# A graph layer on one core: no picked tile in the last iteration, the last inverse roots on GpSimd, and another order of the last two blocks

## The chip, the cores and the metric

The program runs on one core of a Trainium2 chip. The metric is the device time of one execution in microseconds. The kernel before took a median of 521.21 us in 3 runs (520.07 to 522.27). Engines go by the names of the profile: PE is the matrix engine, DVE the vector engine, ACT the scalar engine, POOL is GpSimd, SP issues most of the DMAs.

## The reference

One layer of a graph network with a residual and a layer norm: 3125 nodes with 128 features, 53125 edges sorted by their target node, 64 features on each edge.

```
h_src, h_dst = x[src], x[dst]
messages   = silu(concat(h_src, h_dst, edge) @ W1 + b1) @ W2 + b2
aggregated = segment_sum(messages, dst) / clip(count, 1)
gate       = sigmoid(concat(x, aggregated) @ Wg + bg)
transform  = tanh(concat(x, aggregated) @ Wt + bt)
updated    = gate * x + (1 - gate) * transform
y          = x + layernorm(updated, 1e-5) * gamma + beta
out        = layernorm(y, 1e-5)
```

Each node row needs two inverse roots, one for each layer norm.

## The kernel before, in words

**Staging.** The products of all nodes with the source part and the target part of W1 are made once at the start and stored as two tables in memory. Then 26 iterations run over the edges, 0 to 25, called `FINAL` for the last. An iteration has 4 groups (`NG`, j = 0 to 3) of 4 tiles (`GT`) of 128 edges. The text writes (25,2) for group 2 of iteration 25.

**One group.** SP loads target numbers, edge features and a window of the target table. ACT makes the one-hot rows of the targets (L563, L566). PE multiplies edge features and window into `pre` (L729, the "pre products"). The source rows come in one of two ways. POOL gathers them, one indirect DMA for each tile (L463), and DVE adds them to `pre` (L1076, the "row add"). Or, for the last tile of groups 1 and 3 (`PICKED`), they are picked: DVE compares the source numbers with all node numbers (L1084, five instructions), and PE multiplies the result with the table, held in SBUF in three bf16 parts: 25 blocks times 3 parts, 75 matmuls (L744), 36 of them right behind the pre products and 39 two groups later. ACT makes the silu (L581) and two copies of counts (L584, L586), PE sums over targets (L783, L787), and DVE adds the sums to the node table `aggcnt` (L1096, the "window add").

**The node stage.** Nodes stand in 25 blocks of 128. A block is done two to three iterations after its edges: DVE prepares its counts (L944 to L949), ACT copies its sums (L545), PE makes the products `px` (x, then bias: L701 to L709) and `pa` (sums: L719), ACT copies `px` (L551), DVE makes the gate sum (L970, L975), ACT the tanh (L557), DVE the mix and its moments (L985 to L998), the norms and the output. Both inverse roots come from one chain on DVE, `rsqrt_pair`: a bit trick and three Newton steps on a 128x2 tile, eleven instructions (L1004 to L1015), one root for the inner norm of block b and one for the outer norm of block b - 1. The last block's outer norm has a chain of its own, `norm_one` (L1047 to L1057, eight instructions).

**Order.** Each engine has an instruction stream written out by hand. Iterations 0 to 4 stand in line, 5 to 24 are a hardware loop, 25 stands in line. Engines wait on semaphores. After iteration 25 the streams close the last two blocks: 23 (`LAST - 1`) and 24 (`ENDING`). On DVE this is `close_last`. On ACT the last silu, then the tanh of block 23, then copies and tanh of block 24 follow each other. A gather for group (i,j) is issued when the row add of (i-1,j) is done, so POOL works an iteration ahead.

Of the kernel before, what the change touches and what calls it, by code (L numbers as in the profile page):

```python
# [6 lines left out]
ALU = mybir.AluOpType  # L7
# [8 lines left out]
P = 128  # L16
# [14 lines left out]
PICKED = (1, 3)  # L31
PIECES = 3
# [11 lines left out]
def gnn_kernel(nc, x, xT, src_pt, dst_pt, dst_flat, base_tab, open_tab, efT,  # L44
# [27 lines left out]
    with ExitStack() as ctx:  # L72
# [100 lines left out]
        rstd_one = sb("rstd_one", [P, 1])  # L173
        oblk = sb("oblk", [P, D])
# [78 lines left out]
        added = sem("added")  # L253
        passed = sem("passed")
# [37 lines left out]

        def take_waits(eng):


            eng.sem_inc(passed, 1)
# [18 lines left out]
        def run_iterations(eng, body, between={}):  # L315
# [45 lines left out]
        def _(sp):  # L361
# [18 lines left out]
            def load_sources(i, j):  # L380

                q = PICKED.index(j)
                if not (isinstance(i, int) and i == 1):
                    take_waits(sp)
                    sp.wait_ge(pick_ready[q], i - 1)
# [12 lines left out]
            def body(i):  # L398
                for j in range(NG):
                    if not first(i):  # L400
                        sp.wait_ge(pre_done, i * NG + (j - NG + 1))
                    if not first(i) and j + 1 in PICKED:
                        load_sources(i, j + 1)
# [33 lines left out]
        def _(pool):  # L437
# [13 lines left out]
            def body(i):  # L451
                if first(i):
                    return
                for j in range(NG):
# [7 lines left out]
                    for c in range(gathers(j)):  # L462
# [25 lines left out]
        def _(act):  # L488
# [127 lines left out]
            with act.If(bad_v == 0):  # L616
# [8 lines left out]
                stage_tanh(*in_turn(LAST - 1))  # L625
# [33 lines left out]
        def _(pe):  # L659
# [62 lines left out]
            def pre_products(i, j):  # L722
# [5 lines left out]
                for c in range(GT):  # L728
                    mm = nc.tensor.matmul(pre[j][:, c * D:(c + 1) * D], lhsT=lhs[:, j, c * P:(c + 1) * P],  # L729
                                          rhs=win[:, j, :], start=True, stop=not (c == PC and j in PICKED))  # L730
                if j in PICKED:
                    if isinstance(i, int) and i == 1:
                        for k in range(PIECES):
                            pe.wait_ge(part_ready[k], 1)
                    pe.wait_ge(pick_ready[PICKED.index(j)], i)
# [56 lines left out]
            def body(i):  # L792
                for j in range(NG):
# [4 lines left out]
                    if near(i, j, 1) and (j + 1) % NG in PICKED and not first(near(i, j, 1)[0]):  # L798
# [7 lines left out]
            with pe.If(bad_v == 0):  # L806
# [45 lines left out]
        def _(dve):  # L852
# [4 lines left out]
            nc.vector.memset(mvs[:, :, :], 1.0).then_inc(prep, 1)  # L857
            nc.vector.memset(aggcnt[:, 1, :], 0.0).then_inc(zero_ready, 1)
# [67 lines left out]
            NEWTON = 3  # L926
            AT_MOM1 = 4
            AT_RSTD = AT_MOM1 + 2
# [326 lines left out]
```

## Time and profile before

| | us |
|---|---|
| median of 3 runs | 521.21 |
| profiled execution | 519.81 |
| its span | 518.0 |
| PE busy | 486.8 (94%) |
| DVE busy | 408.8 (79%) |
| POOL busy | 355.0 (69%) |
| ACT busy | 309.1 (60%) |
| matmuls of picking (L744) | 3750 |
| gathers in the iterations (L463) | 350 |

The profile comes from one execution. The span is the time from its first to its last recorded work; the execution's own time is 1.8 us longer. A matmul's weight load (PEld) overlaps the matmul before it. In a timeline the column "idle before" gives how long the engine stood before the row and what released it.

### The profile page before, as it was taken

What the parts mean: (1) busy time and instruction counts of PE and PEld (TensorE: products, weight loads), DVE (VectorE), ACT (ScalarE), POOL (GpSimd) and SP (SyncE); (2) the same over time, 40 slices, a digit from 0 to 9 for tenths busy, and PEclk for the clock granted to TensorE, in tenths of its full rate; (3) what the DMA queues carried; (4) which work ended last, traced back from release to release, by engine and by line L of the source; (5) the groups of instructions that cost most, each with busy time, mean ns of one, the idle gap of its engine ahead of it and who ended that gap; (6) DMA issues with size and microseconds to landing.
All of it is one profiled execution on the core that took longest, in us unless ns stands there. A gap on an engine that the chain in (4) does not pass through costs nothing.

```text
span 518.0 us, 19288 instructions
## 1 busy us (share of the span) xinstructions
PE 486.8 (94%) x5946; PEld 461.5 (89%) x5946; DVE 408.8 (79%) x1297; ACT 309.1 (60%) x806; POOL 355.0 (69%) x372
## 2 busy tenths in 40 slices
PE   5877999999999999999999999999999999999960
PEld 5866999999999999999999999999999999999950
DVE  8764475877888888888888888888888888788876
ACT  3646566667466566656666665666666566666520
POOL 5685767777767777777777777777777777777400
PEclk9998999999999999999999999999999999999995
DMA  7955354554644454554445545444554554454300
GB/s 225 310 155 159 98 127 128 133 131 123 151 117 129 128 138 122 129 147 123 127 126 141 137 120 144 126 124 123 142 135 122 140 136 119 120 158 118 85 7 14
DMA packets 64599, 67.80 MB, mean 131 GB/s; under 512 B 20102, under 2 KB 44637, under 8 KB 64573
## 3 DMA queue, kind: packets, MB, share of 16 engines
q1 hardware_dynamic: 47453, 40.04, 27.5%
q0 software_dynamic: 11712, 24.01, 19.0%
q10 hardware_dynamic: 5408, 3.42, 2.4%
q8 instruction: 13, 0.21, 0.2%
q14 instruction: 13, 0.11, 0.1%
HBM read 62.53 MB, written 4.89 MB: 130 GB/s over the span
## 4 chain that ended last, share of the span: by engine, by line
PE 88%; DMA 4%; DVE 4%; SPq 2%; issue 1%; ACT 0%; DVEq 0%
PE pre L744 41%; PE pre L729 20%; PE pagg L783 17%; PE pagg L787 3%; PE pna L719 3%; DMA w1d<-in_W 2%; PE pnx L701 2%; DMA win<-pdst_d 1%; DMA src_d<-src 1%; PE pre L671 1%; SPq L365 1%; PE pnx L708 0%; PE pre L772 0%; DVE yst L1013 0%; DVE ysq L1011 0%
## 5 line engine op out<-in xcount | busy, mean ns | idle before, releaser
L463 POOL DMA_INDIRECT gath<-psrc_d,idx x350 | 338.8, 968 | 123.3 <-issue 88.5
L744 PE MATMUL pre<-parts,pick 128*128 128x128 bf16 x3750 | 226.0, 219 | 0.0
L744 PEld LDWEIGHTS pre<-parts,pick 128*128 128x128 bf16 x3750 | 215.7, 98 | 5.2
L581 ACT ACTIVATE h<-pre 128x512 f32<-128x512 f32 x104 | 61.7, 593 | 146.6 <-DVE pre L1076 142.3
L729 PE MATMUL pre<-win,lhs 128*128 128x128 f32 x800 | 114.3, 286 | 2.9 <-issue 2.9
L783 PE MATMUL pagg<-onehot,h 128*128 128x64 f32 x832 | 109.0, 274 | 0.7 <-issue 0.7
L1084 DVE TENSOR_TENSOR pick<-srcb,node_ids 128x640 bf16<-128x640 uint16 x250 | 107.2, 493 | 0.7
L783 PEld LDWEIGHTS pagg<-onehot,h 128*128 128x128 f32 x832 | 101.9, 193 | 3.6 <-issue 2.5
L729 PEld LDWEIGHTS pre<-win,lhs 128*128 128x128 f32 x800 | 97.7, 193 | 5.5 <-issue 3.0
L1076 DVE TENSOR_TENSOR pre<-pre,gath 128x512 f32<-128x512 f32 x100 | 62.7, 627 | 18.8 <-PE pre L744 10.4
L563 ACT ACTIVATE lhs<-dstb,base_col 64x512 f32<-64x512 int32 x104 | 74.0, 711 | 5.1 <-DMA lhs<-in_efT 4.5
L566 ACT ACTIVATE lhs<-lhs 64x512 f32<-64x512 f32 x104 | 65.2, 627 | 3.3
L1069 DVE TENSOR_TENSOR onehot<-iota_f,rel 128x256 f32<-128x256 f32 x104 | 44.2, 425 | 19.4 <-issue 17.2
L1096 DVE TENSOR_TENSOR aggcnt<-aggcnt,pagg 128x128 f32 x104 | 29.4, 283 | 29.3 <-PE pagg L787 28.8
L586 ACT ACTIVATE cnt_use<-cnt_use,cnt_win 64x1 bf16<-64x1 bf16 x104 | 30.4, 292 | 3.4
L787 PE MATMUL pagg<-ident,cnt_use 64*128 64x64 bf16 x208 | 23.8, 195 | 0.0
L584 ACT ACTIVATE cnt_use<-cnt_win 64x1 bf16<-64x1 f32 x104 | 21.1, 203 | 2.6
L572 ACT ACTIVATE idx<-src_i 128x4 int32 (+1 forms) x96 | 19.3, 202 | 2.8 <-issue 1.0
L444 POOL DMA_INDIRECT gath<-in_x,src_i x16 | 15.7, 980 | 7.3 <-issue 4.6
L566 ACT ACTIVATION_READ_ACCUMULATOR lhs<-lhs 64x1 f32 x104 | 19.0, 183 | 0.0
L787 PEld LDWEIGHTS pagg<-ident,cnt_use 64*128 64x128 bf16 x208 | 11.6, 95 | 7.0
L719 PE MATMUL pna<-w2a,ablk 128*128 128x256 f32 x48 | 16.7, 429 | 0.0
(134 smaller groups left out, 341.7 us busy)
## 6 DMA issues: line engine op xcount, KB each, us to landing
dstb<-in_dst_flat SPq DMA_DIRECT2D x100, 128.0 KB
lhs<-in_efT SPq DMA_DIRECT2D x100, 128.0 KB
gath<-psrc_d,idx POOLq DMA_INDIRECT x350
win<-pdst_d SPq DMA_DIRECT2D x104, 32.0 KB
srcb<-src_d SPq DMA_DIRECT2D x50, 32.0 KB
xT_blk<-in_xT SPq DMA_DIRECT2D x25, 64.0 KB, 2.1
x_all<-in_x SPq DMA_DIRECT2D x25, 64.0 KB, 4.4
xT_all<-in_xT SPq DMA_DIRECT2D x6, 256.0 KB, 5.6
```

Of the source, the lines that this page charges most:

```text
L463: nc.gpsimd.indirect_dma_start(out=gath[:, j, c, :], out_offset=None, in_=psrc_d, in_offset=bass.IndirectOffsetOnAxis(ap=idx[:, j, c:c + 1 ...
L563: nc.scalar.activation(lhs[DE:P, j, :], dstb[DE:P, j, :], ACT.Abs, bias=base_col[DE:P, bass.ds(i * NG + j, 1)]).then_inc(away_ready, 1)
L566: nc.scalar.activation(lhs[DE:P, j, :], lhs[DE:P, j, :], ACT.Relu, bias=1.0, scale=-1.0, accum_out=cnt_win[DE:P, j:j + 1]).then_inc(ohT_re ...
L581: nc.scalar.activation(h[:, j, :, :], pre[j][:, :].rearrange("p (c f) -> p c f", f=D), ACT.Silu).then_inc(h_ready, 1)
L719: nc.tensor.matmul(pa[s][:, 0:2 * D], lhsT=ablk[s][:, :], rhs=w2a[:, :], start=True, stop=True).then_inc(node_mm, 1)
L729: mm = nc.tensor.matmul(pre[j][:, c * D:(c + 1) * D], lhsT=lhs[:, j, c * P:(c + 1) * P], rhs=win[:, j, :], start=True, stop=not (c == PC a ...
L744: mm = nc.tensor.matmul(pre[j][:, PC * D:(PC + 1) * D], lhsT=pick[PICKED.index(j)][:, b, :], rhs=parts[:, k, b, :], start=False, stop=(b = ...
L783: nc.tensor.matmul(pagg[j % SUMS][:, 0:WIN], lhsT=h[:, j, c, :], rhs=onehot[:, j, c, :], start=(c == 0), stop=(c == GT - 1))
L787: mm = nc.tensor.matmul(pagg[j % SUMS][:, WIN:2 * WIN], lhsT=cnt_use[DE:P, j, k:k + 1].to_broadcast([WIN, P]), rhs=ident16[DE:P, DE:P], st ...
L1069: nc.vector.tensor_tensor(onehot[:, j, :, :], i0, r0, ALU.is_equal).then_inc(oh_ready, 1)
L1076: nc.vector.tensor_tensor(z, z, gath[:, j, 0:gathers(j), :], ALU.add).then_inc(sum_done, 1)
L1084: pk = nc.vector.tensor_tensor(pick[q][:, b0:b0 + SPAN, :], srcb[q][:, :].rearrange("p (a e) -> p a e", a=1) .to_broadcast([P, SPAN, P]), ...
```

## The change

- A tile is picked only from iteration 1 on, as before, and no longer in iteration 25: `is_picked(i, j)` replaces the test on j alone. In iteration 25 POOL gathers four tiles in every group, and DVE adds four. The picking of that iteration goes: its source loads on SP, its comparisons on DVE (which stood in iteration 24), its matmuls on PE.
- So that (25,j) can be told apart where work runs ahead, iteration 24 leaves the loop and stands in line.
- In the closing of the last two blocks the chains of Newton steps go. DVE adds epsilon to a variance (`add_eps`), POOL raises it to the power of -0.5 (`root`, four times), DVE goes on with the result. The chain stays in the loop.
- The closing's order: on ACT the tanh of block 23 stands ahead of the last silu; on PE the sum product of block 24 ahead of its bias product; on DVE the gate sum of block 23 ahead of the last row add, its scaling ahead of the last window add, and the outer norm's moments of block 23 ahead of the gate sum of block 24.

```diff
         def take_waits(eng):
 
...
-            with eng.Fori(LAG + 3, FINAL) as i:
+            with eng.Fori(LAG + 3, FINAL - 1) as i:
                 body(i)
+            body(FINAL - 1)
             body(FINAL)
 
-        def gathers(j):
-
-            return GT - 1 if j in PICKED else GT
+        def is_picked(i, j):
+
+            return j in PICKED and (not isinstance(i, int) or i >= OPENING and i != FINAL)
+
+        def gathers(i, j):
+
+            return PC if is_picked(i, j) else GT
 
         def gathered(i, j):
 
-            return 16 * GT + i * (16 * gathers(j))
+            if j not in PICKED:
+                return i * (16 * GT) + 16 * GT
+            if isinstance(i, int):
+                return 16 * sum(gathers(k, j) for k in range(i + 1))
+            return i * (16 * PC) + 16 * (OPENING * GT - (OPENING - 1) * PC)
...
+            def root(k, y):
+
+                n = 1 if k else 2
+                nc.gpsimd.tensor_tensor(y, var_eps[k][:, 0:n], power[:, 0:n], ALU.pow).then_inc(root_ready, 1)
+
             with pool.If(bad_v == 0):
                 run_iterations(pool, body)
+                pool.wait_ge(power_ready, 1)
+                pool.wait_ge(chain[0], CLOSING + AT_RSTD + 1)
+                root(0, rstd[:, :])
+                pool.wait_ge(chain[0], CLOSING + CHAIN - ROOT + 1)
+                root(1, rstd_out[:, :])
+                pool.wait_ge(chain[1], AT_RSTD + 1)
+                root(2, rstd_end[:, :])
+                pool.wait_ge(chain[1], CHAIN - ROOT + 1)
+                root(3, rstd_one[:, :])
             with pool.Else():
                 pool.wait_ge(pdst_out, 16 * len(STORES))
 
...
                         stage_xg(*in_turn(closed(i)))
+                        stage_tanh(*in_turn(LAST - 1))
                         silu(i, j)
                         break
                     silu(i, j)
@@ -622,7 +664,6 @@
                 act.wait_ge(rest_ready, 1)
                 nc.scalar.activation(parts[:, 1, :, :], rest, ACT.Copy).then_inc(part_ready[1], 1)
                 run_iterations(act, body, {1: halve, 2: keep_fold})
-                stage_tanh(*in_turn(LAST - 1))
                 act.wait_ge(added, ITERS * NG)
                 stage_copy(*ENDING)
                 stage_xg(*ENDING)
...
                 node_agg(*in_turn(LAST - 1))
                 agg_products(FINAL, NG - 1)
+                node_agg(*ENDING)
                 node_bias(*ENDING)
-                node_agg(*ENDING)
             with pe.Else():
                 pe.wait_ge(pdst_sb, NCH)
                 fold()
...
-                after(s, m, AT_APPLY, per)
+            def add_eps(k, var, s, n):
+
+                after(s, 0, n, CHAIN)
+                nc.vector.tensor_scalar(var_eps[k][:, 0:(1 if k else 2)], var, EPS, None, ALU.add).then_inc(chain[s], 1)
+
+            def scale_in(b, s, m, per=CHAIN, less=0):
...
@@ -1142,27 +1193,34 @@
                 dve.wait_ge(added, FINAL * NG + CLOSE)
                 count_rows(*in_turn(LAST - 1))
                 moments_out(*in_turn(LAST - 2), mvs[:, 1, :])
+                gate_sum(*in_turn(LAST - 1))
                 add_rows(FINAL, NG - 1)
                 base = load_base(dve, FINAL, NG - 1)
-                gate_sum(*in_turn(LAST - 1))
                 mix_in(*in_turn(LAST - 1))
+                add_eps(0, mvs[:, :, 1], 0, CLOSING + AT_RSTD)
+                scale_in(*in_turn(LAST - 1), less=ROOT)
                 add_window(FINAL, NG - 1, base)
                 dve.wait_ge(added, ITERS * NG)
                 count_rows(*ENDING)
-                rsqrt_pair(0, LAST - 1)
+                dve.wait_ge(root_ready, 1)
+                norm_out(LAST - 2, 0, mvs[:, 1, 0:1], rstd[:, 1:2])
+                dve.wait_ge(out_ready, LAST - 1)
+                norm_in(*in_turn(LAST - 1), less=ROOT)
+                moments_out(*in_turn(LAST - 1), mv_out[:, :], less=ROOT)
+                add_eps(1, mv_out[:, 1:2], 0, CLOSING + CHAIN - ROOT)
                 gate_sum(*ENDING)
-                after(0, LAST - 1, AT_APPLY, CHAIN)
-                norm_out(LAST - 2, 0, mvs[:, 1, 0:1], rstd[:, 1:2])
-                norm_in(*in_turn(LAST - 1))
-                moments_out(*in_turn(LAST - 1), mvs[:, 1, :])
-                mix_in(*ENDING)
-                after(0, LAST - 1, CHAIN, CHAIN)
-                rsqrt_pair(LAST_S, 0)
-                norm_in(*ENDING)
-                after(LAST_S, 0, AT_APPLY, CHAIN)
-                norm_out(LAST - 1, 0, mvs[:, 1, 0:1], rstd[:, 1:2])
-                moments_out(*ENDING, mv_one[:, :])
-                norm_one(*ENDING, CHAIN_ONE)
+                shift_x(*ENDING)
+                mix_in(*ENDING, shift=False)
+                add_eps(2, mvs[:, 0, 1:2], LAST_S, AT_RSTD)
+                scale_in(*ENDING, less=ROOT)
+                dve.wait_ge(root_ready, 2)
+                norm_out(LAST - 1, 0, mv_out[:, 0:1], rstd_out[:, :])
+                dve.wait_ge(root_ready, 3)
+                norm_in(*ENDING, less=ROOT, y=rstd_end[:, :])
+                moments_out(*ENDING, mv_one[:, :], less=ROOT)
+                add_eps(3, mv_one[:, 1:2], LAST_S, CHAIN - ROOT)
+                dve.wait_ge(root_ready, 4)
+                norm_out(LAST, LAST_S, mv_one[:, 0:1], rstd_one[:, :])
 
             with dve.If(bad_v == 0):
                 prepare(0, 0)
```

On PE, in the last iteration. Before, from the sum product of a finished block (`pna`) on; L744 are the picks, L729 the pre products, L783 and L787 the sums:

```order
L719 MATMUL pna<-w2a,ablk 128x256
L744 MATMUL pre<-parts,pick 128x128 x39
L729 MATMUL pre<-win,lhs 128x128 x4
L783 MATMUL pagg<-onehot,h 128x64 x4
L787 MATMUL pagg<-ident,cnt_use 128x64 x2
L729 MATMUL pre<-win,lhs 128x128 x4
L744 MATMUL pre<-parts,pick 128x128 x36
L783 MATMUL pagg<-onehot,h 128x64 x4
L787 MATMUL pagg<-ident,cnt_use 128x64 x2
L744 MATMUL pre<-parts,pick 128x128 x39
```

Now, from the same place (L760 is the sum product, L770 the pre products, L824 and L828 the sums):

```order
L760 MATMUL pna<-w2a,ablk 128x256
L770 MATMUL pre<-win,lhs 128x128 x4
L824 MATMUL pagg<-onehot,h 128x64 x4
L828 MATMUL pagg<-ident,cnt_use 128x64 x2
L770 MATMUL pre<-win,lhs 128x128 x4
L824 MATMUL pagg<-onehot,h 128x64 x4
L828 MATMUL pagg<-ident,cnt_use 128x64 x2
```

The three groups of picks are gone from between the products and the sums; a fourth, of 36, stood one group earlier.

On DVE, around block 23's mix, before the last window add. Before:

```order
L1076 TENSOR_TENSOR pre<-pre,gath 128x384
L342 TENSOR_LOAD base_i
L342 ISA x2
L970 RECIPROCAL rcp<-pnx 128x1
L975 SCALAR_TENSOR_TENSOR gt<-pna,rcp,xg 128x256
L985 TENSOR_TENSOR diff<-x_all,th 128x128
L986 TENSOR_TENSOR xb<-x_all,beta_bc 128x128
L988 SCALAR_TENSOR_TENSOR mix<-th,diff 128x128
L991 SCALAR_TENSOR_TENSOR upd<-mix,th 128x128
L994 BN_STATS stats<-upd 128x6
L998 BN_AGGR mvs<-stats 128x2
L1096 ISA
```

Now:

```order
L1005 RECIPROCAL rcp<-pnx 128x1
L1010 SCALAR_TENSOR_TENSOR gt<-pna,rcp,xg 128x256
L1126 TENSOR_TENSOR pre<-pre,gath 128x512
L369 TENSOR_LOAD base_i
L369 ISA x2
L1026 TENSOR_TENSOR diff<-x_all,th 128x128
L1018 TENSOR_TENSOR xb<-x_all,beta_bc 128x128
L1030 SCALAR_TENSOR_TENSOR mix<-th,diff 128x128
L1033 SCALAR_TENSOR_TENSOR upd<-mix,th 128x128
L1036 BN_STATS stats<-upd 128x6
L1040 BN_AGGR mvs<-stats 128x2
L1063 TENSOR_SCALAR var_eps<-mvs 128x2
```

The gate sum (`gt`) has moved ahead of the row add, which now takes 512 columns, and an epsilon add follows the moments.

On DVE, the very end of the program, the last block's outer norm. Before:

```order
L1040 TENSOR_SCALAR oblk_end<-ysum,mvs,rstd 128x128
L1030 BN_STATS stats<-ysum 128x6
L1034 BN_AGGR mv_one<-stats 128x2
L1047 TENSOR_SCALAR nhv_one<-mv_one 128x1
L1049 TENSOR_SCALAR yi_one<-nhv_one 128x1
L1054 SCALAR_TENSOR_TENSOR yst_one<-yi_one,nhv_one 128x1
L1057 SCALAR_TENSOR_TENSOR rstd_one<-yst_one,yi_one 128x1
L1054 SCALAR_TENSOR_TENSOR yst_one<-rstd_one,nhv_one 128x1
L1057 SCALAR_TENSOR_TENSOR rstd_one<-yst_one,rstd_one 128x1
L1054 SCALAR_TENSOR_TENSOR yst_one<-rstd_one,nhv_one 128x1
L1057 SCALAR_TENSOR_TENSOR rstd_one<-yst_one,rstd_one 128x1
L1040 TENSOR_SCALAR oblk_end<-ysum,mv_one,rstd_one 128x128
```

Now, from the epsilon add for the last block's inner norm on:

```order
L1063 TENSOR_SCALAR var_eps<-mvs 128x1
L1068 SCALAR_TENSOR_TENSOR scaled<-upd,mvs,gamma_bc 128x128
L1090 TENSOR_SCALAR oblk_end<-ysum,mv_out,rstd_out 128x128
L1074 SCALAR_TENSOR_TENSOR ysum<-scaled,rstd_end,xb 128x128
L1080 BN_STATS stats<-ysum 128x6
L1084 BN_AGGR mv_one<-stats 128x2
L1063 TENSOR_SCALAR var_eps<-mv_one 128x1
L1090 TENSOR_SCALAR oblk_end<-ysum,mv_one,rstd_one 128x128
```

Eight small instructions are replaced by one epsilon add and a wait for POOL; the same happens ahead of `ysum`, where the scaling and the output of block 23 (`oblk_end` from `mv_out`) now stand between add and use.

## Rows read from the trace of the kernel before

**Rows 1.** The page's chain of waits, shares of the span by engine.
```profile
PE 88%; DMA 4%; DVE 4%; SPq 2%; issue 1%; ACT 0%; DVEq 0%
```

**Rows 2.** Stretches: from:to, length, busy us of engines, clock, DMA share, GB/s.
```profile
464.38:482.44 18.06, 18.06 (x232) 17.16 (x229) 14.97 (x50) 11.56 (x32) 13.30 (x14) 1.00 0.50 131
```

**Rows 3.** Chain of waits in order of time, iteration 25: start, us, what.
```profile
480.59 2.01 PE pre L744 x36
...
484.94 2.18 PE pre L744 x39
```

**Rows 4.** Timeline of PE, the end: start, us, instruction, [idle before, releaser].
```profile
479.27 0.23 PE L787 MATMUL pagg<-ident,cnt_use 64*128 64x64 bf16 x2
...
498.41 0.27 PE L708 MATMUL pnx<-biasw,cblk 128*128 128x256 bf16 x1 [1.23 <-DVE cblk L949]
...
500.00 1.08 PE L783 MATMUL pagg<-onehot,h 128*128 128x64 f32 x8 [0.35 <-issue]
...
503.75 0.27 PE L708 MATMUL pre<-biasw,cblk 128*128 128x256 bf16 x1 [2.50 <-DVE cblk L949]
```

**Rows 5.** Timeline of DVE, iterations 24 and 25.
```profile
480.99 0.28 DVE L1096 TENSOR_TENSOR aggcnt<-aggcnt,pagg 128x128 f32 x1
...
482.41 2.14 DVE L1084 TENSOR_TENSOR pick<-srcb,node_ids 128x640 bf16<-128x640 uint16 x5
...
485.17 0.70 DVE L1076 TENSOR_TENSOR pre<-pre,gath 128x512 f32<-128x512 f32 x1
...
487.15 0.57 DVE L1076 TENSOR_TENSOR pre<-pre,gath 128x384 f32<-128x384 f32 x1
...
489.20 0.29 DVE L1096 TENSOR_TENSOR aggcnt<-aggcnt,pagg 128x128 f32 x1 [0.96 <-PE pagg L787]
...
493.35 0.29 DVE L1096 TENSOR_TENSOR aggcnt<-aggcnt,pagg 128x128 f32 x1 [1.40 <-PE pagg L787]
```

**Rows 6.** Timeline of DVE, the closing.
```profile
502.49 0.29 DVE L1096 TENSOR_TENSOR aggcnt<-aggcnt,pagg 128x128 f32 x1
...
509.40 0.17 DVE L1004 TENSOR_SCALAR nhv<-mvs 128x2 f32<-128x2 f32 x1
...
511.57 0.35 DVE L1021 SCALAR_TENSOR_TENSOR scaled<-upd,mvs,gamma_bc 128x128 f32<-128x128 f32 x1
...
513.01 0.15 DVE L1047 TENSOR_SCALAR nhv_one<-mv_one 128x1 f32<-128x1 f32 x1
...
514.74 0.34 DVE L1040 TENSOR_SCALAR oblk_end<-ysum,mv_one,rstd_one 128x128 f32<-128x128 f32 x1
```

**Rows 7.** Timeline of ACT, the tanh of blocks 22 and 24.
```profile
488.44 0.42 ACT L557 ACTIVATE th<-gt 128x256 f32<-128x256 f32 x1
...
506.39 0.42 ACT L557 ACTIVATE th<-gt 128x256 f32<-128x256 f32 x1 [1.95 <-DVE gt L975]
```

**Rows 8.** POOL: rows of its timeline, then the gathers' group.
```profile
1.02 0.12 POOL L439 IOTA node_i<- 128x1 int32 x1
3.88 1.51 POOL L444 DMA_INDIRECT gath<-in_x,src_i  x1 [2.74 <-DMA src_i<-in_src_pt]
...
26.75 3.60 POOL L463 DMA_INDIRECT gath<-psrc_d,idx  x1 [0.30 <-issue]
...
485.28 0.95 POOL L463 DMA_INDIRECT gath<-psrc_d,idx  x1 [0.30 <-issue]
...
L463 POOL DMA_INDIRECT gath<-psrc_d,idx x350 | 338.8, 968 | 123.3 <-issue 88.5
```

**Rows 9.** DMA issues: tensors, queue, kind, count, KB each, us to landing.
```profile
x_all<-in_x SPq DMA_DIRECT2D x25, 64.0 KB, 4.4
```

**Rows 10.** PE before a fall of the clock, and stretches with the clock (columns as above).
```profile
44.14 1.98 PE L729 MATMUL pre<-win,lhs 128*128 128x128 f32 x8 [2.90 <-issue]
...
44.50:45.00 0.50, 0.50 (x4) 0.50 (x4) 0.00 (x0) 0.44 (x3) 0.50 (x1) 0.50 0.96 134
...
505.00:505.50 0.50, 0.00 (x0) 0.00 (x0) 0.42 (x3) 0.00 (x0) 0.00 (x0) 0.51 0.00 0
```

More of the change, by code:

```diff
@@ L31 @@
 PICKED = (1, 3)
+OPENING = 1
 PIECES = 3
@@ L173, in gnn_kernel @@
         rstd_one = sb("rstd_one", [P, 1])
+        mv_out = sb("mv_out", [P, 2])
+        rstd_out = sb("rstd_out", [P, 1])
+        rstd_end = sb("rstd_end", [P, 1])
+        var_eps = [sb(f"var_eps{k}", [P, 2]) for k in range(4)]
+        power = sb("power", [P, 2])
         oblk = sb("oblk", [P, D])
@@ L253, in gnn_kernel @@
         added = sem("added")
+        root_ready = sem("root_ready")
+        power_ready = sem("power_ready")
         passed = sem("passed")
@@ L291, in gnn_kernel @@
         ENDING = (LAST, LAST_S, 0)
+        NEWTON = 3
+        AT_MOM1 = 4
+        AT_RSTD = AT_MOM1 + 2
+        AT_APPLY = AT_RSTD + 2 + 3 * NEWTON
+        AT_MOM2 = AT_APPLY + 2
+        CHAIN = AT_MOM2 + 2
+        CHAIN_ONE = CHAIN + 2 + 2 * NEWTON
+        ROOT = 1 + 3 * NEWTON
+        CLOSING = (LAST - 1) * CHAIN
         def take_waits(eng):
@@ L382, in load_sources @@
                 q = PICKED.index(j)
-                if not (isinstance(i, int) and i == 1):
+                if not (isinstance(i, int) and i == OPENING):
                     take_waits(sp)
-                    sp.wait_ge(pick_ready[q], i - 1)
+                    sp.wait_ge(pick_ready[q], i - OPENING)
                 sp.dma_start(srcb[q][:, :],
@@ L401, in body @@
                         sp.wait_ge(pre_done, i * NG + (j - NG + 1))
-                    if not first(i) and j + 1 in PICKED:
+                    if is_picked(i, j + 1):
                         load_sources(i, j + 1)
@@ L461, in body @@
                         take_waits(pool)
-                    for c in range(gathers(j)):
+                    for c in range(gathers(i, j)):
                         nc.gpsimd.indirect_dma_start(
@@ L729, in pre_products @@
                     mm = nc.tensor.matmul(pre[j][:, c * D:(c + 1) * D], lhsT=lhs[:, j, c * P:(c + 1) * P],
-                                          rhs=win[:, j, :], start=True, stop=not (c == PC and j in PICKED))
-                if j in PICKED:
-                    if isinstance(i, int) and i == 1:
+                                          rhs=win[:, j, :], start=True, stop=not (c == PC and is_picked(i, j)))
+                if is_picked(i, j):
+                    if isinstance(i, int) and i == OPENING:
                         for k in range(PIECES):
                             pe.wait_ge(part_ready[k], 1)
-                    pe.wait_ge(pick_ready[PICKED.index(j)], i)
+                    pe.wait_ge(pick_ready[PICKED.index(j)], i - (OPENING - 1))
                     picked_rows(j, 0, HALF)
@@ L797, in body @@
                         node_agg(*in_turn(closed(i, 1)))
-                    if near(i, j, 1) and (j + 1) % NG in PICKED and not first(near(i, j, 1)[0]):
+                    if near(i, j, 1) and is_picked(*near(i, j, 1)):
                         picked_rows((j + 1) % NG, HALF, NB).then_inc(pre_done, 1)
@@ L857, in _ @@
             nc.vector.memset(mvs[:, :, :], 1.0).then_inc(prep, 1)
+            nc.vector.memset(power[:, :], -0.5).then_inc(power_ready, 1)
             nc.vector.memset(aggcnt[:, 1, :], 0.0).then_inc(zero_ready, 1)
@@ L983, in mix_in @@
                     dve.wait_ge(bc_in, 32)
+                nc.vector.tensor_tensor(xb[s][:, :], x_all[:, bass.ds(b, 1), :].rearrange("p a f -> p (a f)"),
+                                        beta_bc[:, :], ALU.add).then_inc(chain[s], 1)
+            def mix_in(b, s, m, per=CHAIN, shift=True):
+                dve.wait_ge(th_ready, b + 1)
+                dve.wait_ge(blk_in[s], m * 32 + 32)
                 xv = x_all[:, bass.ds(b, 1), :].rearrange("p a f -> p (a f)")
                 nc.vector.tensor_tensor(diff[s][:, :], xv, th[s][:, D:2 * D], ALU.subtract).then_inc(chain[s], 1)
-                nc.vector.tensor_tensor(xb[s][:, :], xv, beta_bc[:, :], ALU.add).then_inc(chain[s], 1)
-                after(s, m, 2, per)
+                if shift:
+                    shift_x(b, s, m)
+                after(s, m, 2 if shift else 3, per)
                 nc.vector.scalar_tensor_tensor(out=mix[s][:, :], in0=th[s][:, 0:D], scalar=1.0, in1=diff[s][:, :],
@@ L1126, in body @@
                         count_rows(*in_turn(closed(i)))
-                    if j in PICKED and near(i, j, NG):
+                    if near(i, j, NG) and is_picked(*near(i, j, NG)):
                         pick_sources(*near(i, j, NG))
```

31 lines of the change are left out of this document (13 added, 18 removed).

## The prediction

> **What bounds the kernel now.** I read the page's chain of waits first: PE holds 88% of it [rows 1]. Then the stretches: an iteration of the steady state, 464.38 to 482.44, has PE busy for the whole of its 18.06 us, DVE for 14.97, ACT for 11.56, POOL for 13.30 [rows 2]. So up to the last iteration the time is PE's order of work, and a change there is worth what it takes from PE, until another engine is late. Then the timelines of the end. Names: (25,2) is group 2 of iteration 25, the last; "the window add" is the DVE add that puts a group's sums into the node table (L1096). Up to (25,1) DVE waits for PE: 1.40 us before the window add at 493.35 [rows 5]. After it the waits turn round: PE stands 1.23 us and 2.50 us for DVE's counts [rows 4]. From the last window add at 502.49 to the end of the last output at 514.74 + 0.34 = 515.08 [rows 6] nothing but the node stage of the last two blocks runs, 12.6 us, nearly all of it one DVE instruction after another.
>
> **Step 1: the last iteration picks nothing.** PE loses 36 and 39 picking matmuls, twice: 2.01 + 2.18 us on the chain [rows 3], together 8.38 us. DVE loses two times five pick comparisons, 2.14 us each time (the second is at 482.41, [rows 5]); both sit in iteration 24, one ahead. SP loses two small loads. POOL gains two gathers, ACT nothing. The two row adds that now take four tiles instead of three cost 0.13 us more each, 0.70 against 0.57 (485.17 and 487.15, [rows 5]).
>
> Not all 8.38 us arrive, because DVE is late next. I walk from the last point that stays: PE's sums of (24,2) end at 479.27 + 0.23 = 479.50 [rows 4], since iteration 24 still picks.
> - DVE's window add and counts after them take 480.99 to 482.41, 1.4 us; without the first pick group DVE is early enough to start at once, so they end at 480.9. From 482.41 to 485.17 there are 2.76 us, less the pick's 2.14: the row add of (25,0) starts at 481.6 instead of 485.17 [rows 5].
> - From there DVE's own work up to the window add of (25,1) is 493.35 - 485.17 = 8.18 us, less its waits for PE of 0.96 and 1.40: 5.82, plus 0.13 [rows 5]. That gives 487.55.
> - On the way DVE needs the tanh of block 22. It ended at 488.86, 2.99 us after the row add of (25,0) [rows 7]; now 482.3 + 2.99 = 485.3, and DVE is there at about 485.0: 0.3 us of wait. The window add of (25,1) starts at 487.9 instead of 493.35, 5.45 us earlier.
> - From here to the last window add (9.14 us) the order is the old one, DVE's reciprocal-root chain, counts, the node products, tanh, the mix. Added on DVE: 0.13 for the row add of (25,3), and an epsilon add and the scaling of block 23, together some 0.47. On ACT the tanh of block 23 now stands ahead of the silu of (25,3); queued behind it are that silu, the counts' copies and with them PE's last sums. The row add that the silu needs comes after the gate sum anyway, and DVE's mix covers the sums. The last window add moves by 5.45 - 0.6 = 4.85 us.
>
> The gathers. POOL needs 0.94 + 0.30 us for each; the last now starts at 485.28 [rows 8], two more would put it at 487.8 and its end at 488.7. A landing time of a gather isn't in any row; a 64 KB load of as many rows lands in 4.4 us [rows 9], and zero is the other end, so the data of (25,3) are there between 488.7 and 493.1, against a row add at about 495. For (25,2), whose last gather ends at 483.7, the need is at 486.8: with 4.4 us, DVE would wait 1.3 us there. I take half, 2.2 us, which is hidden in both places.
>
> **Step 2: roots by POOL, and the order.** Old stretch: 12.6 us. Out go two chains of eleven tiny DVE instructions, 509.40 to 511.57 (2.17 us; the first a little shorter), and one of eight, 513.01 to 514.74 (1.73) [rows 6]: 6.0 us. In come three epsilon adds, 0.17 each by the like of 509.40 and a little between, 0.2: +0.6. The norm of block 23 used to cover the tanh of block 24; now it runs before that gate sum, and the tanh is bare: 0.42 [rows 7] and two hand-overs of 0.04, +0.5. Under this wait goes the x + beta add, -0.2 (an estimate: the window add of as many elements takes 0.29, some of it overlapped). The scaling of block 23 is done before the window add, -0.35; the scaling of block 24 (0.35) and the output of block 23 (0.34 as for 514.74, 0.3 with its overlap) lie in the wait for a root [rows 6]. Waiting for the output of block 22 before its source is overwritten, and the new dependences, +0.2. So 12.6 - 6.0 + 0.6 + 0.5 - 0.2 - 0.35 - 0.35 - 0.3 + 0.2 = 6.7 us plus two bare roots. The other two roots are covered: the first by scaling, window add and counts (about 1.5 us), the second by the gate, tanh and mix of block 24.
>
> What a root L costs no row shows. From below: a POOL instruction on one column, 0.12 us, and two hand-overs of 0.1, 0.3 us. From above: the longest POOL row, 3.60, and the same, 3.8. The nearest row in kind is the usual gather, 0.94, the one POOL instruction here that is a routine over 128 rows [rows 8]; L = 1.15. Then the end takes 6.7 + 2.3 = 9.0 us instead of 12.6, 3.6 us less.
>
> A first call can be dearer: the first gather took 1.51 us against 0.94 [rows 8], and 0.57 more on the first root would still lie under its 1.5 us of cover, or nearly. The Trainium skill (GPSIMD Engine Reference, Instruction dispatch) says that the first call of a freshly loaded kernel costs about 6 us more, which no profile row marks; by that, as an estimate, the first root would be some 5.6 us late and the saving 2.8.
>
> **Sum.** 4.85 + 3.6 = 8.4 us. The profiled execution took 519.81 us (span 518.0), so 511.4; the median before, 521.21, is 1.4 above that execution, and I carry the difference to it: 512.8 us.
>
> **Rivals.**
> 1. The clock falls. PE was idle for 2.90 us before 44.14, and the granted clock went from 1.00 to 0.50 there; it did so again at 505.0, after little work [rows 10]. Both levels then are 2.4 and 1.2 GHz. In the new end PE has nothing from about 490.0 (sums of (25,2), x product) to 493.1 (counts of block 23), 3.1 us. At half clock the products of the two blocks (498.41 to 500.00 less 0.35 idle: 1.24 us) and the last sums (1.08 us) take twice as long [rows 4]; 0.3 of that DVE's mix covers: +2.0, 514.8 us. Against it: the idle 2.50 us before 503.75 [rows 4] were over before it fell. The Trainium skill (TensorE: Matmul & The Clock Gate, Part 1) says that the gate follows how busy PE has been and runs on its own time, so one execution may show it and the next not; the rows agree as far as they go.
> 2. Slow roots. L = 2 costs 2 x 0.85 on the bare ones and 0.5 on the first: 515.0; L = 3, 518.
> 3. The picks' whole 8.38 us arrive, because DVE's waits hide more than I counted: the last window add moves 7.8 us, the sum is 11.4, 509.8. For it: DVE's busy share of 83% in the steady state; against it, the walk above.
> 4. Slower. The roots alone can do it. With L over 1.5 the first is bare too: 8.4 = 2(L - 1.15) + (L - 1.5) gives L = 4.1. From there on the kernel is slower; at L = 5 it takes 524. For it: POOL rows of 3.60 exist, and a power is a routine, not an adder; against it, such rows are rare (the mean of the 350 gathers is 0.968, [rows 8]).
> That the change doesn't do what it says I exclude: the order of PE has no picks left there, POOL has 30 gathers in line and four powers.
>
> **Chances.** Forecast 0.43; clock 0.25; slow roots 0.15; all of the picks 0.07; slower 0.04; late gathers or another small loss 0.06, near 514. What can be told from no change is 0.5%, 2.6 us, so from 518.6 down it is faster: all of the forecast, the clock, the picks and the small losses, and 0.11 of the slow roots, 0.92; the same 0.04, slower 0.04. The range: the best case is L = 0.3, 1.3 better (the two covered pieces become bare) or rival 3, 509.8; upward the clock with L = 2 gives 517. So 509.8 to 517.0.
>
> **What would show it.** Right: no picks after iteration 24; DVE's last window add near 497.7; POOL's powers about 1 us from the epsilon add to the next DVE instruction; last output done near 506.7. Wrong: DVE waiting for a gather before a row add of iteration 25; a granted clock of 0.5 before the last sums; a power of 2 us or more; or PE still the last releaser before the window add of (25,2).

## The result, and the profile after

Seven runs of each kernel on one chip gave 515.83 us after (513.94 to 517.76) against 520.08 before (518.39 to 522.66): ratio 0.9906, 95% interval 0.9882 to 0.9931. The change makes the kernel 0.9% faster. The forecast was 512.8 us; the saving is 4.25 us where the sum gave 8.4.

The profiled execution took 516.41 us, span 514.5 (before 519.81 and 518.0). The page's chain of waits, shares of the span by engine, looks as in [rows 1]; TensorE's order of work still bounds the body:

```profile
PE 89%; DMA 4%; SPq 2%; DVE 2%; issue 2%; ACT 0%; POOL 0%; DVEq 0%; POOLq 0%
```

The walk of the prediction had its anchor at the end of PE's sums of (24,2), 479.50 before. After, they end at 481.33 + 0.23 = 481.56, here 2.06 us later. That delay arises in the first 54 us, far ahead of the rows that the change alters. The timeline of PE from there to the end, answering [rows 4] (start, us, instruction, in brackets the idle time before and what ended it):

```profile
481.33 0.23 PE L828 MATMUL pagg<-ident,cnt_use 64*128 64x64 bf16 x2
...
490.58 1.08 PE L824 MATMUL pagg<-onehot,h 128*128 128x64 f32 x8 [1.15 <-DVE onehot L1119]
...
495.31 0.37 PE L749 MATMUL pnx<-biasw,cblk 128*128 128x256 bf16 x1 [2.68 <-DVE cblk L984]
...
495.55 1.20 PE L742 MATMUL pre<-wx,xT_blk 128*128 128x256 f32 x2
496.54 1.06 PE L760 MATMUL pna<-w2a,ablk 128*128 128x256 f32 x2
499.51 1.94 PE L824 MATMUL pagg<-onehot,h 128*128 128x64 f32 x8 [1.91 <-issue]
```

No picks (L785) stand there any more, and PE waits 2.68 us for the counts of block 23. But the same eight sums take 1.08 us at 490.58 and 1.94 at 499.51. The stretches say why (from:to, length, busy us and count of PE, PEld, DVE, ACT, POOL, granted clock, DMA share, GB/s): the clock fell to its lower level, 1.2 GHz, at about 492.1, while PE was at work, and stayed.

```profile
491.50:492.00 0.50, 0.50 (x5) 0.38 (x5) 0.41 (x3) 0.00 (x0) 0.01 (x1) 1.00 0.04 16
492.00:492.50 0.50, 0.50 (x2) 0.05 (x1) 0.41 (x3) 0.00 (x0) 0.00 (x0) 0.64 0.35 49
500.00:502.00 2.00, 1.67 (x9) 1.39 (x8) 0.93 (x5) 0.00 (x0) 0.83 (x1) 0.50 0.00 0
```

DVE's timeline from the last iteration to the end, answering [rows 5, 6] (L1146 is the window add, L1126 the row add, L1063 the epsilon add, L1090 the output):

```profile
487.65 0.29 DVE L1026 TENSOR_TENSOR diff<-x_all,th 128x128 f32<-128x128 f32 x1 [0.25 <-ACT th L598]
...
490.18 0.28 DVE L1146 TENSOR_TENSOR aggcnt<-aggcnt,pagg 128x128 f32 x1
...
497.69 0.48 DVE L1010 SCALAR_TENSOR_TENSOR gt<-pna,rcp,xg 128x256 f32<-128x256 f32 x1 [1.38 <-PE pna L760]
498.10 0.69 DVE L1126 TENSOR_TENSOR pre<-pre,gath 128x512 f32<-128x512 f32 x1
...
501.81 0.29 DVE L1146 TENSOR_TENSOR aggcnt<-aggcnt,pagg 128x128 f32 x1 [0.97 <-PE pagg L828]
...
508.96 0.15 DVE L1063 TENSOR_SCALAR var_eps<-mv_one 128x1 f32<-128x1 f32 x1
509.77 0.35 DVE L1090 TENSOR_SCALAR oblk_end<-ysum,mv_one,rstd_one 128x128 f32<-128x128 f32 x1 [0.66 <-POOL rstd_one L498]
```

No row add waits for a gather; the last gather started at 490.56 and the last row add at 498.10. What DVE waits for are two products of PE at the lower clock, 1.38 and 0.97 us. The roots on POOL, answering [rows 8]:

```profile
500.61 0.83 POOL L498 TENSOR_TENSOR rstd<-var_eps,power 128x2 f32<-128x2 f32 x1 [9.10 <-DVE var_eps L1063]
504.49 0.56 POOL L498 TENSOR_TENSOR rstd_out<-var_eps,power 128x1 f32<-128x1 f32 x1 [3.05 <-DVE var_eps L1063]
507.37 0.62 POOL L498 TENSOR_TENSOR rstd_end<-var_eps,power 128x1 f32<-128x1 f32 x1 [2.32 <-DVE var_eps L1063]
509.19 0.54 POOL L498 TENSOR_TENSOR rstd_one<-var_eps,power 128x1 f32<-128x1 f32 x1 [1.20 <-DVE var_eps L1063]
```

Between the profiled executions, from one point to the next:

| from | to | before | after | gain |
|---|---|---|---|---|
| program's start | PE sums of (24,2) end | 479.50 | 481.56 | -2.06 |
| there | window add (25,1) | 13.85 | 8.62 | 5.23 |
| there | last window add (25,3) | 9.14 | 11.63 | -2.49 |
| there | last output ends | 12.59 | 8.31 | 4.28 |
| there | end of the span | 2.92 | 4.38 | -1.46 |
| around the span | | 1.81 | 1.91 | -0.10 |

The sum is 3.40, the difference of 519.81 and 516.41. Two rows were not in the forecast: 2.49 us lost ahead of the last window add (0.6 was), and 1.46 us behind the last output, where the only thing the program still has to do is to store it and to leave.

### The profile page after: what moved, and what is told of

Its sections match the earlier page's. It is cut to its first block, busy times and chain, and to the rows that moved or that the text cites. A ratio compares the mean times of both kernels' runs of the same rounds, so it can differ in the third digit from the quotient of the medians.

```text
span 514.5 us, 18836 instructions
## 1 busy us (share of the span) xinstructions
PE 482.9 (94%) x5796; PEld 456.6 (89%) x5796; DVE 399.6 (78%) x1262; ACT 309.0 (60%) x806; POOL 369.1 (72%) x378
## 4 chain that ended last, share of the span: by engine, by line
PE 89%; DMA 4%; SPq 2%; DVE 2%; issue 2%; ACT 0%; POOL 0%; DVEq 0%; POOLq 0%
PE pre L785 40%; PE pre L770 20%; PE pagg L824 18%; PE pagg L828 3%; PE pna L760 3%; DMA w1d<-in_W 2%; PE pnx L742 2%; PE pre L712 1%; DMA win<-pdst_d 1%; DMA src_d<-src 1%; SPq L392 1%; PE pnx L749 1%; SPq L369 0%; PE pre L760 0%; PE pre L813 0%
## 5 line engine op out<-in xcount | busy, mean ns | idle before, releaser
L490 POOL DMA_INDIRECT gath<-psrc_d,idx x352 | 349.8, 994 | 117.2 <-issue 107.4
L785 PE MATMUL pre<-parts,pick 128*128 128x128 bf16 x3600 | 217.3, 219 | 0.0
L785 PEld LDWEIGHTS pre<-parts,pick 128*128 128x128 bf16 x3600 | 207.4, 98 | 5.1
L770 PE MATMUL pre<-win,lhs 128*128 128x128 f32 x800 | 115.2, 288 | 3.1 <-issue 3.1
L824 PE MATMUL pagg<-onehot,h 128*128 128x64 f32 x832 | 109.8, 276 | 3.3 <-issue 2.2
L824 PEld LDWEIGHTS pagg<-onehot,h 128*128 128x128 f32 x832 | 102.7, 194 | 6.2 <-issue 3.8
L770 PEld LDWEIGHTS pre<-win,lhs 128*128 128x128 f32 x800 | 98.7, 194 | 5.8 <-issue 3.2
L1134 DVE TENSOR_TENSOR pick<-srcb,node_ids 128x640 bf16<-128x640 uint16 x240 | 101.7, 488 | 0.7
L1126 DVE TENSOR_TENSOR pre<-pre,gath 128x512 f32<-128x512 f32 x100 | 62.9, 629 | 18.7 <-PE pre L785 10.6
L1146 DVE TENSOR_TENSOR aggcnt<-aggcnt,pagg 128x128 f32 x104 | 29.4, 283 | 33.2 <-PE pagg L828 31.5
L828 PE MATMUL pagg<-ident,cnt_use 64*128 64x64 bf16 x208 | 23.9, 196 | 0.0
L828 PEld LDWEIGHTS pagg<-ident,cnt_use 64*128 64x128 bf16 x208 | 11.6, 95 | 7.1
L760 PE MATMUL pna<-w2a,ablk 128*128 128x256 f32 x48 | 17.1, 439 | 0.0
```

Source lines behind the costliest of these rows:

```text
L490: nc.gpsimd.indirect_dma_start(out=gath[:, j, c, :], out_offset=None, in_=psrc_d, in_offset=bass.IndirectOffsetOnAxis(ap=idx[:, j, c:c + 1 ...
L760: nc.tensor.matmul(pa[s][:, 0:2 * D], lhsT=ablk[s][:, :], rhs=w2a[:, :], start=True, stop=True).then_inc(node_mm, 1)
L785: mm = nc.tensor.matmul(pre[j][:, PC * D:(PC + 1) * D], lhsT=pick[PICKED.index(j)][:, b, :], rhs=parts[:, k, b, :], start=False, stop=(b = ...
L824: nc.tensor.matmul(pagg[j % SUMS][:, 0:WIN], lhsT=h[:, j, c, :], rhs=onehot[:, j, c, :], start=(c == 0), stop=(c == GT - 1))
L828: mm = nc.tensor.matmul(pagg[j % SUMS][:, WIN:2 * WIN], lhsT=cnt_use[DE:P, j, k:k + 1].to_broadcast([WIN, P]), rhs=ident16[DE:P, DE:P], st ...
L1126: nc.vector.tensor_tensor(z, z, gath[:, j, 0:gathers(i, j), :], ALU.add).then_inc(sum_done, 1)
```

## Experiments

Each kernel was timed in five rounds against the kernel before on the same chip. "Engine time" is, in a profile, the stretch from the end of PE's sums of (24,2) to the end of the last output (before 35.58 us, after 28.56); "tail" is from there to the end of the span. This takes the start out of the comparison: the sums of (24,2) end anywhere from 477.7 to 483.4 us in these profiles (unpick_two, which changes the work ahead of them, left aside).

| kernel | median us (range, runs) | ratio (95%) | engine time | tail |
|---|---|---|---|---|
| after_again | 515.82 (513.11 to 517.07, 6) | 0.9900 (0.9870 to 0.9931) | 28.66 | 4.4 |
| picks_only | 514.51 (514.25 to 519.34, 6) | 0.9904 (0.9871 to 0.9936) | 31.24 | 2.8 |
| roots_only | 518.88 (517.46 to 521.57, 12) | 0.9979 (0.9961 to 0.9998) | 31.64 | 4.1 |
| warm | 513.55 (512.25 to 515.48, 6) | 0.9868 (0.9842 to 0.9894) | 27.05 | 4.3 |
| late_pool | 522.23 (520.21 to 525.35, 12) | 1.0042 (1.0014 to 1.0071) | 35.59 | 5.2 |
| newton_last | 512.77 (510.49 to 516.25, 6) | 0.9872 (0.9828 to 0.9915) | 27.58 | 2.9 |
| warm_start | 512.18 (510.70 to 513.06, 6) | 0.9841 (0.9805 to 0.9876) | 26.48 | 4.4 |
| best | 510.48 (509.63 to 513.23, 6) | 0.9810 (0.9786 to 0.9834) | 27.39 | 2.9 |
| unpick_two | 513.40 (512.28 to 514.03, 6) | 0.9872 (0.9849 to 0.9895) | | 2.8 |

### The two halves apart: after_again, picks_only, roots_only

after_again is the changed kernel once more. picks_only has the old roots and order; roots_only picks in the last iteration:

```diff
-            return j in PICKED and (not isinstance(i, int) or i >= OPENING and i != FINAL)
+            return j in PICKED and (not isinstance(i, int) or i >= OPENING)
```

> The changed kernel once more, for its spread and a second trace, on one chip with the three below. Theory 1 (clock): the last iteration leaves PE so little work that its clock falls there in most executions; expected a granted clock of 0.5 at the sums of (25,3), the last window add about 20 us after PE's sums of (24,2), total about 4.9 us under the kernel before. Theory 2 (DVE and hand-overs): the clock does not decide; an execution with the clock at 1.00 through the end would show the same 20 us. Also open: the first trace ended 4.4 us after the last output on DVE, before it was 2.9; if that belongs to the change it is there again.

> Only the first part: no picks in iteration 25, Newton roots and the old closing order. Theory 1: the last window add moves as in the changed kernel, 2.7 us with a fallen clock, 5.3 us without (there is no epsilon add and scaling ahead of it), and the 12.6 us after it stay: total 2.7 to 5.3 us under before, near 3. Theory 2: 5 us whatever the clock. If PE's picks arrived whole, 8.4.

> Only the second part: roots by POOL and the new closing order, iteration 25 picks as before. PE is busy up to the last iteration's end, so the clock should hold up to the last sums. The last window add comes about 0.5 us later than before (epsilon add, scaling), the stretch after it takes 8.3 us instead of 12.6: total 3.8 us under before by both theories. Together with the first part, theory 1 expects the two to add up within 1 us; a root costs 0.65 to 0.75 us from epsilon add to use.

after_again shows the marks of the change again: the clock at 0.50 from 491.5 on, the last window add 20.34 us behind the sums of (24,2), a tail of 4.4 us.

In engine time the picks alone save 35.58 - 31.24 = 4.34 us, the roots alone 3.94, together 8.28; both at once only 7.0. picks_only missed its number: theory 1 had 2.7 us with a fallen clock, and the last window add moved 4.31 (18.68 behind the anchor instead of 22.99) although the clock fell there too, at 494.9, ahead of the products of both blocks and of the last sums. The DVE rows of picks_only show the difference (L1117 is the row add, L1001 the gate sum, L1137 the window add):

```profile
497.52 0.68 DVE L1117 TENSOR_TENSOR pre<-pre,gath 128x512 f32<-128x512 f32 x1
...
499.59 0.48 DVE L1001 SCALAR_TENSOR_TENSOR gt<-pna,rcp,xg 128x256 f32<-128x256 f32 x1 [1.26 <-PE pna L751]
...
502.12 0.29 DVE L1137 TENSOR_TENSOR aggcnt<-aggcnt,pagg 128x128 f32 x1
```

In the old order the row add of (25,3), which the last sums need, does not wait for the slow sum product of block 23. In the new order it stands behind the gate sum and waits with it (497.69 and 498.10 above), and the last sums come later by that. So the low clock costs most of its price only together with the new order. This is read from the rows; no run has the old order with the new roots.

The runs are less sharp. picks_only (0.9904) can't be told from the whole change (0.9900), and four of its six runs lie at 514.3 to 514.6, two at 518.9 and 519.3. roots_only saves 1.1 us by the medians (519.96 before), not 3.94. Part of what is missing shows in the tail: the kernels with the last root on POOL need 4.1 to 4.4 us from the last output to the end, those without 2.8 to 2.9. That would leave a saving of some 2.7 us; why the medians show only 1.1 isn't explained (see the end of the next section).

### The clock at the end: warm

Idle matmuls into an unused bank hold PE's activity up where it waits in the end, 36 ahead of the counts' product of block 23 and 20 ahead of the last sums. Nothing reads them.

```diff
+                        if isinstance(i, int) and i == FINAL:
+                            spin(36)
                         node_bias(*in_turn(closed(i)))
...
                 node_agg(*in_turn(LAST - 1))
+                spin(20)
                 agg_products(FINAL, NG - 1)
```

> The changed kernel with 36 idle matmuls on PE ahead of the bias product of block 23 and 20 ahead of the last sums; they write a PSUM bank that nobody reads any more. Theory 1: the granted clock stays 1.00 up to the last sums, DVE's 1.4 us wait for the sum product of block 23 shrinks to 0.2, the last window add comes 2 us earlier, total about 2 us under the changed kernel. Theory 2: within 0.5 us of it, or slower by what the idle matmuls delay.

The time is 513.55, 2.3 us below after_again by the medians; the intervals of the two ratios overlap. In this profile the clock did not stay up, as theory 1 had it: it fell at 492.4 and came back under the idle matmuls.

```profile
494.00:496.00 2.00, 2.00 (x24) 2.00 (x21) 1.41 (x6) 0.31 (x1) 0.00 (x0) 0.56 0.16 41
496.00:500.00 4.00, 3.21 (x41) 2.85 (x38) 2.54 (x10) 1.84 (x5) 0.00 (x0) 1.00 0.00 0
```

The last sums take 1.08 us again, the last window add waits for nothing and comes 18.87 us behind the anchor, and the engine time is 27.05. Theory 2, which had 20 us at any clock, falls by that row and by warm_start below.

### The tail: late_pool and newton_last

late_pool is the kernel before with one POOL power more, read by nothing, waiting for the last output:

```diff
                 run_iterations(pool, body)
+                pool.wait_ge(power_ready, 1)
+                pool.wait_ge(out_ready, NB)
+                nc.gpsimd.tensor_tensor(spare[:, :], ones[:, 0:1], power[:, 0:1], ALU.pow)
```

> The kernel before, with one GpSimd power more (128x1, its result is read by nothing) that waits for the last output on VectorE. It asks where the 1.4 us go that every kernel with the roots on GpSimd gives back behind its last store: 4.3 us from the end of the last output to the end of the span, against 2.8 to 2.9 where GpSimd is done early. Theory 1 (GpSimd's own way out of the program takes 4.74 us from the end of its last instruction, as it did after 509.73, 509.41 and 508.77, and ends last): the power ends some 0.7 us behind the last output, and the span ends 5.4 us behind it instead of 2.9: 522.5 us, 2.5 above the kernel before, ratio 1.005. Rival (the tail goes with the store, or with where the code of the program lies): 2.9 us as before, 520.0, ratio 1.000.

newton_last is warm with the last root on DVE again:

```diff
-                add_eps(3, mv_one[:, 1:2], LAST_S, CHAIN - ROOT)
-                dve.wait_ge(root_ready, 4)
-                norm_out(LAST, LAST_S, mv_one[:, 0:1], rstd_one[:, :])
+                norm_one(*ENDING, CHAIN_ONE, less=ROOT)
```

> The kernel warm, with only its last inverse root taken back to VectorE's Newton steps; GpSimd's last instruction then ends some 1.8 us earlier. Theory 1 (GpSimd's way out ends last): the last output comes about 1.0 us later than in warm (Newton's chain takes 1.73 us from the variance to the output before, the power 0.72), but the span ends 2.9 us behind it and no longer 4.35: 0.4 us faster than warm, 513.1 against 513.55. Rival (the 4.35 us don't depend on GpSimd): 1.0 us slower than warm, 514.6.

The timeline of late_pool ends so, and its span at 518.5:

```profile
512.92 0.35 DVE L1047 TENSOR_SCALAR oblk_end<-ysum,mv_one,rstd_one 128x128 f32<-128x128 f32 x1
513.29 0.31 SPq L351 DMA_DIRECT2D out_x<-oblk_end  x1
513.42 0.57 POOL L475 TENSOR_TENSOR spare<-ones,power 128x1 f32<-128x1 f32 x1 [29.02 <-DVE oblk_end L1047]
```

The output and its store are those of before, and the engine time is the same to 0.01 us; only POOL ends late, and the tail grows from 2.9 to 5.2 us, the median by 2.06. From the end of POOL's last instruction to the end of the span it is 4.5 us here, and 4.74 in the profile after (509.73 to 514.47), 4.6 to 4.75 in roots_only, warm and warm_start. In newton_last POOL is done at 502.81, the end of the timeline reads

```profile
505.50 0.35 DVE L1097 TENSOR_SCALAR oblk_end<-ysum,mv_one,rstd_one 128x128 f32<-128x128 f32 x1
505.87 0.31 SPq L375 DMA_DIRECT2D out_x<-oblk_end  x1
```

and the span ends at 508.7: a tail of 2.9 us. Theory 1 holds in the rows: POOL's way out of the program is 1.6 to 1.9 us longer than that of the output with its store, and it sets the end when POOL works last. The last root on POOL saves 1.0 us on DVE and costs 1.45 behind it. The runs of late_pool show the cost clear of noise; the 0.4 us that newton_last should save they can't show (0.9872 against 0.9868 for warm, runs from 510.5 to 516.3). What POOL does in these 4.5 us no row shows.

### The clock at the start: warm_start

Idle matmuls in the opening as well:

```diff
                 first_rows(NG - 1)
+                idle(36)
                 for j in range(NG):
                     first_products(j)
...
+                    if isinstance(i, int) and i == 0 and j == 2:
+                        idle(48)
```

> The kernel warm, with 36 idle matmuls in the opening ahead of the first products (2.64 us of waiting at 33.2) and 48 ahead of the products of window (1,0) (3.3 us of waiting at 42.6). It asks what sets the start of the last iterations, which lies between 479.5 and 483.4 us in the six profiles though nothing in the change touches the opening. Theory 1 (TensorE's clock, granted at 0.50 to 0.54 in the stretch 45 to 50 of five of them): it stays near 1.00 there, the sums of window (24,2) end at 479 to 480 instead of 482.1, and the time is 510.5 to 511.5 us with less spread, against 513.55 of warm. Rival (the opening is set by other engines and transfers, TensorE catches up): the same place within 0.5 us, 513.5. Third: the idle matmuls push real work back where they do not fit the wait, up to 1 us slower.

The clock stays at 1.00 from 15 to 55 us and up to about 502; before, it fell once between 44 and 50 [rows 10]. The sums of (24,2) end at 479.93, and the median is 1.4 us below warm, with less spread; it lies between theory 1 (510.5 to 511.5) and the rival (513.5), and its interval overlaps that of warm. In the end the clock falls only at 501.7, behind PE's last product, and the walk can be read without the clock:

```profile
498.22 0.29 DVE L1163 TENSOR_TENSOR aggcnt<-aggcnt,pagg 128x128 f32 x1
```

The last window add starts 18.28 us behind the anchor (before 22.99, after 20.25), and the last output ends 8.19 us later.

### Both, and one step further: best, unpick_two

best is warm_start with newton_last's edit. unpick_two also leaves the picks out of the last iteration but one:

```diff
-            return j in PICKED and (not isinstance(i, int) or i >= OPENING and i != FINAL)
+            return j in PICKED and (not isinstance(i, int) or OPENING <= i < FINAL - 1)
```

> Both remedies together: the changed kernel with the idle matmuls in the opening and at the end (warm_start), and its last inverse root on VectorE (newton_last). If the cost of GpSimd's late end and of the fallen clock are separate, the saving of newton_last against warm (a tail of 2.84 us instead of 4.37, an output 1.0 us later: 0.4 to 0.5) comes off warm_start's 512.18: 511.7 us, ratio 0.983, and the profile shows the granted clock at 1.00 from the opening to some 500 us and the end of the span 2.8 to 2.9 us behind the last output. Rival (one of them was chance of where the start lay): 512.2 or more.

> The kernel best, with no tile picked in the last iteration but one either (its two picks of 36 and 39 matmuls a tile become two gathers on GpSimd). It asks whether GpSimd's gathers, which cost the change nothing in the last iteration, become the bound: 16 gathers of some 0.97 us are 15.5 us of an iteration that takes 18.0, VectorE has 0.84 of it busy, 15.0. Theory 1 (TensorE sets the pace there, GpSimd's 15.5 us fit): 1 to 2.5 us faster than best, 509.2 to 510.7. Rival (GpSimd is behind with its gathers by then, and the sums of the rows wait for them): VectorE waits for the gather of windows (24,3) to (25,3), no gain or up to 1 us slower, 511.7 to 512.7.

best is the fastest of all, 510.48 us (511.7 was expected), 1.9% below the kernel before, and its interval (up to 0.9834) lies below that of the change; that of warm_start it overlaps. Its tail is 2.9 us, and its clock is 1.00 from the opening to 500.4, in PE's last products. Its profiled execution was its slowest, 513.23, with the sums of (24,2) at 480.99 although the clock had not fallen before; so the clock is not all that moves the start.

unpick_two is 2.9 us slower than best, more than the 1 us that the rival gave it. DVE waits for gathers, as the rival said; its timeline in iteration 25, two of the row adds:

```profile
481.44 0.70 DVE L1142 TENSOR_TENSOR pre<-pre,gath 128x512 f32<-128x512 f32 x1 [3.07 <-DMA gath<-psrc_d,idx]
...
486.41 0.70 DVE L1142 TENSOR_TENSOR pre<-pre,gath 128x512 f32<-128x512 f32 x1 [2.18 <-DMA gath<-psrc_d,idx]
```

POOL's rows in that stretch are one gather after another:

```profile
480.13 0.95 POOL L491 DMA_INDIRECT gath<-psrc_d,idx  x1 [0.31 <-issue]
481.38 0.95 POOL L491 DMA_INDIRECT gath<-psrc_d,idx  x1 [0.30 <-issue]
```

One starts every 1.25 us. The 0.97 us of my expectation left out the 0.30 between two: 16 gathers are 20.0 us, more than the 18.06 of an iteration [rows 2], and with two picks (14 gathers, 17.5) POOL has 0.6 us to spare. In the change only the last iteration has 16; its last gather ends at 491.51, its last row add starts at 498.10, and nothing is late.

The gathers are not the whole loss. Waiting for them leaves PE idle, the clock falls at 484.9 and is back at 1.00 only from 495.5. The idle matmuls of the end then take twice as long and hold up the product of block 23's counts behind them. A stretch in it, PE's row of the 36 and DVE's wait:

```profile
492.00:494.00 2.00, 2.00 (x21) 2.00 (x20) 0.89 (x4) 0.00 (x0) 0.00 (x0) 0.50 0.03 8
490.94 4.05 PE L840 MATMUL pre<-parts,pick 128*128 128x128 bf16 x36
495.66 0.17 DVE L1021 RECIPROCAL rcp<-pnx 128x1 f32<-128x1 f32 x1 [2.67 <-ACT xg L591]
```

In best the 36 take 2.17 us. From the window add of (25,1) to the last one, where no row add waits for a gather, unpick_two needs 12.05 us and best 9.67. So 2.4 of the 2.9 us are lost there, mostly by idle matmuls at the low clock; without them the late gathers would leave about the time of best, an estimate from these rows that no run tests.

## Why the prediction was right or wrong

- **Picks, 4.85 us at the last window add: right, but only where the clock is kept.** (25,1) came 5.23 us earlier (forecast 5.45), with 0.25 us of wait for the tanh of block 22 (0.3). The last window add gained 22.99 - 18.28 = 4.71 us in warm_start and 2.74 in the change itself.
- **The clock: the step that failed.** The sum put nothing in for it; I made it rival 1 with a chance of 0.25 and 2.0 us, and it fell in both profiles of the change. What it costs in the change's order is 20.25 - 18.28 = 1.97 us, with the place (products of both blocks, last sums) and the price as worked out; that the old order pays less of it (picks_only) I did not see. The argument against it, that 2.50 us of idle PE before 503.75 had been over before a fall, was read from one execution: there the fall came at 505, here at 492.1, after waits of only 0.30 and 1.15 us among work. The Trainium skill (TensorE: Matmul & The Clock Gate, Part 1) says that the gate follows how busy PE has been, on its own time. The traces agree: the fall came at 492.1, 491.5 and 494.9 in after, after_again and picks_only and at 501.7 in warm_start, which fills PE's waits; and with one and the same order on PE it came 10.3 us behind the anchor in warm and 18.8 in newton_last.
- **Roots: the term was mis-sized.** L came out at 0.66 us bare instead of 1.15 (DVE's wait before 509.77), and 0.75 us pass at the other bare root, from the end of the epsilon add at 507.28 to 508.03; the end took 8.31 us instead of 9.0, a gain of 4.28 against 3.6. Rivals 2 and 4 fall by the same rows. The first power, on two columns, took 0.83 us, the others 0.54 to 0.62. The Trainium skill (GPSIMD Engine Reference, Instruction dispatch) gives the first call of a freshly loaded kernel about 6 us more. For the power this case shows no such cost: the first took 0.83 us, and DVE did not wait for it; the measurement decides.
- **Gathers: right.** No row add waited. The landing, for which I took 2.2 us, can be read in unpick_two: in its last iteration the three row adds that waited start 1.6 to 1.7 us after the end of their group's last gather (484.83 to 486.41, for one); in (24,3) it was 2.8.
- **Behind the last output: not in the sum at all.** I carried the 2.9 us of before over unchanged. They are 4.38, because POOL is now among the last to leave. This takes back a third of what the roots save, and it was to be read nowhere in the profile before, where POOL was done at 486.2.
- **The carry to the median.** I added 1.4 us because the median of three runs lay above the profiled one. By the later medians, 519.63 to 520.17, it was 0.2; this error hid part of the others.

So from 511.4 of the profiled execution: 2.11 for the last window add (4.85 against 2.74), -0.68 for the roots, 1.46 for the tail and 0.10 around the span make 514.4; the late start, 2.06, makes 516.4. The time lay inside the range because that reached to the fallen clock with slow roots; the roots were quick, and the tail and the start took their place. That is luck.

Open: the start. By subtracting each profile's engine time and tail from the spans of all runs, the sums of (24,2) end on the average at 479.9 before (34 runs) and 480.6 after (13 runs), each with a scatter of 1.5 us, an estimate that can't tell 0.6 us from nothing. From 122 us on all profiles run at one pace, to within 0.8 us; the difference arises in the first 54 us, and it goes with the clock there. From 10 to 60 us the mean granted clock is 0.97 in before, late_pool and newton_last, where the sums end at 477.7 to 479.5; 0.93 in after_again, roots_only and warm (481.1 to 482.4); 0.90 in after and picks_only (481.6 and 483.4). The runs without a profile look alike: of the change's seven, the three near 514 had a mean clock of 0.974 to 0.976 over the whole execution, the three above 516 one of 0.968 or 0.969. Whether the low clock makes the start late or comes with it isn't shown: held at 1.00, the sums end at 479.9 in warm_start and 481.0 in best. The same estimate puts the start of roots_only at 481.4 (12 runs), and why that is 1.5 us later than before is open too.

## What to carry to other kernels

Work that is taken off TensorE at a program's end leaves it idle, and here what remained ran at half clock: price the products still to come at both levels, and look at which waits on other engines the slow ones set. Idle matmuls over the waits held or brought back the clock here, but at the low clock they take twice as long themselves and can hold up real work, as in unpick_two. Ask which engine's way out ends last before it gets the last instruction of a program: by the rows a chain on VectorE beat a shorter power on GpSimd there by 0.4 us. Read a queue's pace from start to start of its rows, with the gap that stands in brackets, and not from the duration of one.

## What was not expected of the hardware

The span ends 4.5 to 4.75 us after GpSimd's last instruction when that is late, and 2.8 to 2.9 us after the last VectorE output otherwise, the store of 26.5 KB included. A power of 128x1 on GpSimd takes 0.54 to 0.63 us, one of 128x2 0.83 to 0.87, and 0.66 us pass on VectorE between the end of the epsilon add and the output that uses it. Idle matmuls brought a fallen clock back in the middle of the end: in warm it read 0.50 from 493 to 494 and 1.00 from 496 to 500.
